# First batches of a fused attention and expert kernel: loads, constants and the first shift rows in another order

## The edit

The loads at the start come in another order (wk, x and context of batch 0, wq, bq, bk, x of batch 1, wv, bv, context of batch 1, wo and the rest), and one semaphore for all of them becomes four. Batch 0 is normalized and its keys are made before the product bv Wo, which PE now does at the end of step 1. The residual sums of batches 0 and 1 follow it, and the third and fourth loads wait for them. The constant rows of `k_stack` move from POOL to DVE, where all constant rows of a buffer are written together, at the end of steps 1 and 2. The shift rows of batches 0 and 1 are issued one step earlier on SP, behind the load. ACT's two stores of zeros move to the end of step 2. In the routing, three events of DVE become drains or a later place in DVE's order; at the start of the experts an event becomes a drain (neither is shown below).

```diff
@@ -300,12 +302,8 @@
-                for dst, src in ((wq_sb[:], wq_t), (wk_raw, wk_t), (wv_raw, wv_t), (wo_sb[:], wo_t), (router_sb[:], router_t)):
-                    sp.dma_start(dst, src.rearrange("(k p) n -> p k n", p=P)).then_inc(s_w, 16)
-                for dst, src in ((bq_sb, bq), (bk_sb, bk), (bv_sb, bv)):
-                    sp.dma_start(dst[:], src).then_inc(s_w, 16)
-                sp.dma_start(out_bias[:], bo.rearrange("(o d) -> o d", o=1).to_broadcast([TOK, D])).then_inc(s_w, 16)
-                sp.dma_start(router_bias[:], router_b.rearrange("(o d) -> o d", o=1).to_broadcast([TOK, EXPERTS])).then_inc(s_w, 16)
+                def columns_in(dst, src, arrived):
+                    sp.dma_start(dst, src.rearrange("(k p) n -> p k n", p=P)).then_inc(arrived, 16)
@@ -316,17 +314,13 @@
                     c = r - 2 - LAG["peaked"]
-                    if looped or 0 <= c < BATCH:
...
-                        b = c % NB
-                        if c == 0 and not looped:
-                            sp.wait_ge(s_late, N_LATE)
-                        sp.wait_ge(S["max_t"], st.value(c + 1))
-                        sp.dma_start(q_stack[b][SHIFT_ROW:SHIFT_ROW + 1].rearrange("o p k e t -> o (p k e) t").bitcast(F32),
-                                     neg_max_t[b][:].bitcast(F32)).then_inc(s_shift[b], 16)
+                    if looped or 1 < c < BATCH:
+                        shift_row(st, c)
                     second_half(st, r - 4, first_b)
-                    if looped or r < BATCH:
+                    if looped or 0 < r < BATCH:
                         load(st)
+                    if not looped and r in (5, 6):
+                        shift_row(st, r - 5)
                     c = r - 3 - LAG["output"]
@@ -334,12 +328,23 @@
                     first_half(st, r - 3, first_a)
...
+                def shift_row(st, c):
+
+                    b = c % NB
+                    if c == 0 and st.i is None:
+                        sp.wait_ge(s_late, N_LATE)
+                    sp.wait_ge(S["max_t"], st.value(c + 1))
+                    sp.dma_start(q_stack[b][SHIFT_ROW:SHIFT_ROW + 1].rearrange("o p k e t -> o (p k e) t").bitcast(F32),
+                                 neg_max_t[b][:].bitcast(F32)).then_inc(s_shift[b], 16)
...
                 def load(st):
                     r = st.base
                     b, row = r % NB, st.value(r)
                     if r >= NB:
                         sp.wait_ge(S["ctx_l"], st.value(r - NB + 1))
+                        if r in (NB, NB + 1) and st.i is None:
+                            sp.wait_ge(S["resid"], r - NB + 1)
@@ -402,8 +407,19 @@
-                for r in range(2):
-                    step(Step(sp, r, None, {}))
+                columns_in(wk_raw, wk_t, s_wk)
+                load(Step(sp, 0, None, {}))
+                columns_in(wq_sb[:], wq_t, s_w)
+                for dst, src in ((bq_sb, bq), (bk_sb, bk)):
+                    sp.dma_start(dst[:], src).then_inc(s_w, 16)
+                sp.dma_start(x_in[1][:], x[TOK:2 * TOK, :]).then_inc(s_x_in[1], 16)
+                columns_in(wv_raw, wv_t, s_wv)
+                sp.dma_start(bv_sb[:], bv).then_inc(s_wv, 16)
+                sp.dma_start(ctx_in[1][:], ctx_t[1].rearrange("k p n -> p k n")).then_inc(s_ctx_in[1], 16)
+                columns_in(wo_sb[:], wo_t, s_wo)
+                sp.dma_start(out_bias[:], bo.rearrange("(o d) -> o d", o=1).to_broadcast([TOK, D])).then_inc(s_wo, 16)
+                columns_in(router_sb[:], router_t, s_wo)
+                sp.dma_start(router_bias[:], router_b.rearrange("(o d) -> o d", o=1).to_broadcast([TOK, EXPERTS])).then_inc(s_wo, 16)
@@ -469,6 +484,10 @@
+                def residual(st):
+                    nc.gpsimd.tensor_tensor(x1[:, bass.ds(st.row("prepare"), 1), :].rearrange("p o d -> p (o d)"), x_in[st.buf("prepare")][:], out_bias[:],
+                                            ALU.add).then_inc(S["resid"], 1)
@@ -476,11 +495,10 @@
                         st.after_dma(s_x_in, "prepare", 16)
-                        nc.gpsimd.tensor_tensor(x1[:, bass.ds(st.row("prepare"), 1), :].rearrange("p o d -> p (o d)"), x_in[b][:], out_bias[:],
-                                                ALU.add).then_inc(S["resid"], 1)
+                        if st.base > 1:
+                            residual(st)
@@ -500,6 +518,10 @@
+                    if st.i is None and st.base == 1:
+                        pool.wait_ge(S["on_b"], 1)
+                        residual(Step(pool, 0, None, {}))
+                        residual(st)
@@ -519,18 +541,10 @@
-                    if st.i is None and st.base < NB:
-
-                        pool.drain()
-                        nc.gpsimd.memset(k_stack[st.base][SHIFT_ROW:P].bitcast(F32), 1.0).then_inc(s_late, 1)
-                        pool.drain()
@@ -564,13 +578,13 @@
-                act.dma_start(tag_table[0:SLOTS, :].rearrange("(p r) c -> p (r c)", p=ZERO_PARTS), zeros[0:ZERO_PARTS, :]).then_inc(s_zero, 16)
-                act.dma_start(token_rows[0:1, :].rearrange("o (p n) -> (o p) n", p=2), zeros[0:2, :]).then_inc(s_zero, 16)
@@ -614,6 +628,9 @@
                     values(st, 1, turn[0], "values")
+                    if st.i is None and st.base == 2:
+                        act.dma_start(tag_table[0:SLOTS, :].rearrange("(p r) c -> p (r c)", p=ZERO_PARTS), zeros[0:ZERO_PARTS, :]).then_inc(s_zero, 16)
+                        act.dma_start(token_rows[0:1, :].rearrange("o (p n) -> (o p) n", p=2), zeros[0:2, :]).then_inc(s_zero, 16)
@@ -625,28 +642,6 @@
-                dve.wait_ge(s_w, 16 * 10)
...
-                dve.drain()
-                nc.vector.tensor_tensor(q_bias[:], q_scale[:].unsqueeze(1).to_broadcast([P, KD, 2]),
-                                        bq_sb[:].unsqueeze(2).to_broadcast([P, KD, 2]), ALU.mult).then_inc(s_const, 1)
-                nc.vector.tensor_copy(wk_h[:], wk_raw).then_inc(S["on_a"], 1)
-                nc.vector.tensor_copy(wv_h[:], wv_raw).then_inc(S["on_a"], 1)
-                dve.wait_ge(S["on_a"], 2)
-                nc.vector.tensor_tensor(wk_l[:], wk_raw, wk_h[:].bitcast(F32), ALU.subtract).then_inc(s_const, 1)
-                nc.vector.tensor_tensor(wv_l[:], wv_raw, wv_h[:].bitcast(F32), ALU.subtract).then_inc(s_const, 1)
-                nc.vector.tensor_copy(bv_cols[:], bv_sb[:].unsqueeze(2).to_broadcast([P, KD, TOK])).then_inc(s_const, 1)
-
-                dve.wait_ge(S["on_a"], 3)
-                nc.vector.tensor_tensor(out_bias[:], turn[0][0:TOK, 0:D], out_bias[:], ALU.add).then_inc(S["on_b"], 1)
-
@@ -655,6 +650,11 @@
+                def constant_rows(b):
+                    nc.vector.memset(k_stack[b][SHIFT_ROW:P].bitcast(F32), 1.0).then_inc(s_late, 1)
+                    nc.vector.memset(q_stack[b][SHIFT_ROW:P].bitcast(F32), 0.0).then_inc(s_late, 1)
+                    nc.vector.memset(v_ones[b][:, :, :, DH:TILE_V], 1.0).then_inc(s_late, 1)
@@ -663,6 +663,29 @@
+                stats_in(Step(dve, 0, None, {}))
+                dve.wait_ge(s_wk, 16)
+                nc.vector.tensor_copy(wk_h[:], wk_raw).then_inc(S["on_a"], 1)
...
+                nc.vector.tensor_scalar(place_bit[:], place_no[:], DH, None, ALU.bitwise_and)
+                dve.wait_ge(S["on_a"], 1)
+                nc.vector.tensor_tensor(wk_l[:], wk_raw, wk_h[:].bitcast(F32), ALU.subtract).then_inc(s_const, 1)
...
+                dve.wait_ge(s_w, 16 * 3)
+                dve.drain()
+                nc.vector.tensor_tensor(q_bias[:], q_scale[:].unsqueeze(1).to_broadcast([P, KD, 2]),
+                                        bq_sb[:].unsqueeze(2).to_broadcast([P, KD, 2]), ALU.mult).then_inc(s_const, 1)
+                stats_in(Step(dve, 1, None, {}))
+                dve.wait_ge(s_wv, 32)
+                nc.vector.tensor_copy(wv_h[:], wv_raw).then_inc(S["on_a"], 1)
+                nc.vector.tensor_copy(bv_cols[:], bv_sb[:].unsqueeze(2).to_broadcast([P, KD, TOK])).then_inc(S["on_a"], 1)
+                dve.wait_ge(S["on_a"], 2)
+                nc.vector.tensor_tensor(wv_l[:], wv_raw, wv_h[:].bitcast(F32), ALU.subtract).then_inc(S["on_a"], 1)
                 def choose(st):
@@ -733,7 +755,10 @@
-                    stats_in(st)
+                    if st.i is not None or st.base > 2:
+                        stats_in(st)
+                    if st.i is None and st.base == 1:
+                        dve.wait_ge(s_const, N_CONST)
@@ -785,24 +810,26 @@
-                    if st.i is None and st.base < 2:
-
-                        for b in range(NB):
-                            part, value = ((q_stack[b][SHIFT_ROW:P].bitcast(F32), 0.0), (v_ones[b][:, :, :, DH:TILE_V], 1.0))[st.base]
-                            nc.vector.memset(part, value).then_inc(s_late, 1)
+                    if st.i is None and st.base == 1:
+                        stats_in(Step(dve, 2, None, {}))
+                        dve.wait_ge(S["on_a"], 5)
```

(99 more changed lines are left out.)

## What the kernel has to compute

```python
def reference(x, ctx, ...):            # x (32, 100, 256), ctx (32, 361, 256), float32
    q = (layernorm(x) @ Wq.T + bq)     # 16 heads of 16
    k, v = ctx @ Wk.T + bk, ctx @ Wv.T + bv
    attn = softmax(einsum('bqhd,bkhd->bhqk', q, k) / 4)
    x = x + (attn @ v) @ Wo.T + bo
    y = layernorm(x)
    # 16 experts, top 2 by y @ router.T + router_b, capacity 500 tokens each, in order of token
    # out of each expert: gelu(y @ w1[e] + b1[e]) @ w2[e] + b2[e], weighted by the gate
    return x + experts(y)
```

## Where the time went without the edit

| | before |
|---|---|
| median of 3 runs | 1033.47 us (1033.26 to 1039.06) |
| the profiled execution | 1038.96 us, its span 1037.2 us |
| mean granted clock of TensorE, share of full speed | 0.958 |
| PE busy | 924.9 us (89%) |
| DVE busy | 672.7 us (65%) |
| ACT busy | 591.4 us (57%) |
| POOL busy | 623.1 us (60%) |

### One profiled run, no edit

One profiled execution on the slowest core, in us unless ns is written; L12 is line 12 of the kernel. 1 busy time (PEld: TensorE's weight loads), 2 busy tenths in 40 slices (PEclk: granted clock), 3 DMA queues, 4 the chain that ended last, 5 costly groups with the idle time before them and its releaser, 6 DMA issues. The chain is left out here.

```text
span 1037.2 us, 24985 instructions
## 1 busy us (share of the span) xinstructions
PE 924.9 (89%) x8740; PEld 820.9 (79%) x8740; DVE 672.7 (65%) x1729; ACT 591.4 (57%) x1317; POOL 623.1 (60%) x669
## 2 busy tenths in 40 slices
PE   2659999999999999999999844999999999999993
PEld 1558888888888888888887723999888898989892
DVE  3336778787878787877877633665566665566641
ACT  1436667677776767676765532555555555545551
POOL 4835666666666666676652335267666666666645
PEclk9879999999999999999999865999999999999997
DMA  4455556565656566666544215256555565555533
GB/s 121 121 140 132 147 133 153 131 156 130 153 134 156 128 151 134 151 146 139 138 110 102 65 56 143 70 131 161 135 130 129 128 147 149 140 136 125 132 65 40
DMA packets 120044, 131.98 MB, mean 127 GB/s; under 512 B 47634, under 2 KB 101573, under 8 KB 120002
## 3 DMA queue, kind: packets, MB, share of 16 engines
q1 hardware_dynamic: 79036, 110.89, 42.0%
q0 software_dynamic: 37312, 17.19, 10.4%
q10 hardware_dynamic: 3654, 3.34, 1.1%
HBM read 60.30 MB, written 15.37 MB: 73 GB/s over the span
## 5 line engine op out<-in xcount | busy, mean ns | idle before, releaser
L656 DVE TENSOR_REDUCE neg_max<-peak_ps 100x1 f32<-100x362 f32 x512 | 259.4, 527 | 115.8 <-PE peak_ps L868 111.8
L543 ACT ACTIVATE probs<-score_ps 120x400 f32<-120x400 f32 (+1 forms) x384 | 191.0, 508 | 94.5 <-PE score_ps L848 92.1
L868 PE MATMUL peak_ps<-k_all,q_stack 96*100 96x362 f32 x512 | 183.0, 364 | 8.9 <-DVE neg_max L656 7.6
L1259 ACT ACTIVATE hidden<-hid_ps,b_sb 128x500 f32<-128x500 f32 x128 | 86.7, 678 | 167.9 <-PE hid_ps L1198 143.7
L848 PE MATMUL score_ps<-q_stack,k_all 128*120 128x200 f32 (+1 forms) x768 | 157.4, 288 | 13.6 <-DMA q_stack<-neg_max_t 13.0
L848 PEld LDWEIGHTS score_ps<-q_stack,k_all 128*120 128x120 f32 (+1 forms) x768 | 122.3, 186 | 38.4 <-issue 29.9
L1380 POOL DMA_INDIRECT out_x<-rows_out,token x64 | 140.1, 2190 | 18.9 <-issue 18.9
L1336 DVE TENSOR_TENSOR hid_l<-hidden,hid_h 128x500 fp32r<-128x500 f32 x128 | 86.0, 672 | 29.4 <-ACT hid_h L1261 29.1
L1392 POOL DMA_INDIRECT rows_in<-token_rows,index x64 | 92.2, 1441 | 18.1 <-issue 18.1
L868 PEld LDWEIGHTS peak_ps<-k_all,q_stack 96*100 96x100 f32 x512 | 86.1, 169 | 16.3 <-DVE neg_max L656 14.6
L1214 PE MATMUL out_ps<-w,hid_h 128*125 128x256 f32 x512 | 94.5, 282 | 3.2 <-DVE hid_l L1336 3.2
(11 more groups left out here) (151 smaller groups left out, 2073.2 us busy)
## 6 DMA issues: line engine op xcount, KB each, us to landing
x_all<-in_w SPq DMA_DIRECT2D x16, 1024.0 KB
w_raw<-in_w SPq DMA_DIRECT2D x16, 1024.0 KB, 5.3
q_stack<-q_hl SPq DMA_DIRECT2D x256, 50.0 KB, 3.5
ctx_in<-in_ctx_t SPq DMA_DIRECT2D x32, 362.0 KB, 5.5
k_all<-k_h SPq DMA_DIRECT2D x128, 90.5 KB, 3.4
k_all<-k_l SPq DMA_DIRECT2D x128, 90.5 KB, 2.3
k_all<-k_all SPq DMA_DIRECT2D x64, 181.0 KB, 2.6
q_stack<-q_stack SPq DMA_DIRECT2D x64, 100.0 KB, 2.1
```

Source lines behind the costliest of these rows:

```text
L543: nc.scalar.activation(probs[u % RING][0:n, :], score_ps[u % 2][0:n, 0:4 * TOK], ACT.Exp).then_inc(S[f"exp{u}"], 1)
L656: nc.vector.tensor_reduce(neg_max[b][:, h:h + 1], peak_bank(b, h + (h > 1))[0:TOK, 0:KEYS_EVEN], AXIS_X, ALU.max, negate=True).then_inc(S[ ...
L868: mm(peak_bank(b, h + (h > 1))[0:TOK, 0:KEYS_EVEN], q_stack[b][0:PART_ROWS, p, t, e, :], k_stack[b][0:PART_ROWS, p, t, :], start=True, sto ...
L1259: nc.scalar.activation(hidden[f % 2][:], hid_ps[f % 2][:, 0:CAPACITY], ACT.Gelu, bias=b1_sb[p][:, f:f + 1]).then_inc(T[f"gelu{f}"], 1)
```

## On the chip

New time over old: 1.0034, so close to no change.

| | before | after |
|---|---|---|
| median of 20 runs each | 1036.34 us | 1040.47 us |
| the profiled execution, its span | 1038.96 us, 1037.2 us | 1041.92 us, 1040.1 us |
| granted clock of TensorE in it | 0.958 | 0.953 |

The changed kernel is slower: ratio 1.0034, 95% interval 1.0018 to 1.0049, some 3.5 us or a third of a percent, where 15.3 us less were forecast. One run of 1832.94 and one of 1078.74 us, which the ratio leaves out, are among the 20.

The account below looks back on a forecast made before the run. PE, running a batch every 16 to 17 us, was taken as the bound after a start held by loads and SP's queue. First scores 14.3 us earlier plus the 1.04 us wait made 15.3 us: 1018.5 us, range 1013 to 1025.

Parts of the forecast that it names:

- The loads and the keys: Start: with batch 0's loads in front, keys at about 10 us instead of 21.59, first copy at 23.4 instead of 27.68.
- The new wait for the residual: Start, SP queue: holds the third load and the first copies behind it until 22.7 us, costing q copies some 4 us.
- The first scores: PE, batch 0: shift row out at about 50.8 us, scores at about 53.2 instead of 67.54, 14.3 us earlier.
- A batch that starts earlier should end the whole program earlier by as much: Loop after the first 70 us: PE runs a batch every 16 to 17 us, so the start's gain reaches the end.
- The 1.04 us wait for the second shift row goes too: PE, second shift row: its 1.04 us wait vanishes, bringing the sum to 15.3 us.
- Fewer semaphores in the routing: DVE routing: counted with the constant rows moved to DVE as the rest, put at zero.
- The rival that was named: DVE's constant rows, about 14 us, delay first maxima to near 60 us; with late loads, 1031 us; no separate chance given.

## Afterwards

### Why the prediction was wrong

The prediction said 1018.5 us, 15.3 us less on a time of 1033.5 (which would be 1018.2); measured was a ratio of 1.0034, some 3.5 us more. The start did win time: at batch 2 the changed kernel was 12.1 us ahead. Two losses of about the same size took it back, and more; with either one removed the kernel was faster than before.

One is a single `dve.drain()` in the routing, which runs once per batch and lengthened the loop's period from 16.85 to 17.13 us. With an event's wait in its place and all else of the change kept, the ratio was 0.9965 (interval 0.9941 to 0.9989), and with the new routing alone in the old kernel it was 1.0106 (1.0071 to 1.0142). The other is that PE's wait for the first shift row moved on to batch 2, where it cost 10 us of the lead. With the shift rows of all batches issued behind the load, and the drain kept, the ratio was 0.9966 (0.9944 to 0.9988). With both taken back it was 0.9910 (0.9881 to 0.9938), 10.8 us less than before: even then over 4 us short of the forecast.

- **The loads and the keys.** Forecast: keys at about 10 us, low part of k done at about 22, first copy at 23.4. Measured 9.54, 22.33 and 23.87. Right. The new wait for the residual was priced at some 4 us of head start for the copies of q. No run leaves it out, but the trace fits: the first copy of k's low part went out at 27.69, 5.4 us after that part was done, where before the two were 0.03 us apart (33.52 and 33.49). The load that waits is that of batch 3, the fourth and not the third.
- **The first scores.** Forecast 53.2 us, measured 56.67. The shift row went out nearly as forecast (51.91 against 50.8). What was mis-sized was its landing, 4.8 us from issue to the first matmul instead of the 2.4 of before: now it is issued 0.5 us behind a context load of 362 KB, where before it came 1.1 us behind a copy of 181 KB. No run was made for this alone, but two others bear it out. With both losses taken back the row again went out 0.5 us behind the load and took 4.3 us. With only the routing put back its maxima came late, so that it went out 4.4 us behind the load, and it took 1.9 us.
- **"A batch that starts earlier should end the whole program earlier by as much."** This step failed. It needs that nothing on the way stays at its old time, and SP's queue did. The change moved the shift rows of batches 0 and 1 by hand; that of batch 2 is issued in the loop and stayed behind 10 copies. In the kernel before, PE stood still for 10.31 us at batch 0 while the queue went on, and batch 2's row went out at 98.47 us, right when its maxima were there (98.45). In the changed kernel PE came 12.1 us earlier and the queue only 5.5: the row went out at 92.97 with its maxima there at 86.3. PE waited 6.54 us and then ran at a granted clock of 0.50, 1.2 GHz, over the next seven microseconds, and the lead fell from 12.1 to 2.0 us within one batch. With that row issued behind the load it went out at 85.36, PE waited 1.78 us, and at batch 3 the kernel was still 8.5 us ahead. The prediction had the SP queue as the bound for the first shift row and did not follow it for the next two.
- **"The 1.04 us wait for the second shift row goes too."** It did, but the queue paid: moved in front of other copies, the row held the whole queue from 67.2 to 70.65 us until its maxima came.
- **Fewer semaphores in the routing, put at zero.** This step failed too, and is the loop's whole loss. It gave no reason, and it looked at what was removed and not at the drain that was put in. A wait for an event already past costs no time that the trace shows; a drain right behind a maximum holds DVE until that maximum is through. The operation behind it starts 0.62 us after the maximum's start instead of 0.45, and everything up to the next maxima moves 0.18 us, in a chain for which PE waits. In two steps of three it moves DVE's tag, a product of two SBUF tensors, under a subtraction of POOL, and the tag takes 0.52 us instead of 0.16; in one of these two the next maxima follow 0.54 us later than before. Together the period rose from 16.85 to 17.13 us: 0.27 us times 28 batches is 7.6 us, and from batch 3 to the last one the kernel went from 2.0 us ahead to 5.8 behind.
- **The rival that was named**, constant rows on DVE ending near 60 us, did not come to pass: they end at 37.7 us. They do hold PE for 3.07 us at the first maxima, which the prediction had at nothing.

The Trainium skill bears on both parts of the drain's cost. "VectorE: DVE Perf Modes", section "The DRAIN you can't avoid", says that in a chain of eight copies a semaphore after each one cost nothing extra. No run here leaves both the semaphore and the drain out, so this is not tested by itself; what the traces show is the other side, that the next operation starts 0.45 us behind the maximum's start where only an event's wait stands between them, and 0.62 us where an explicit drain does. "SBUF — State Buffer", section "SBUF: two separate sides", says that a VectorE operation with two SBUF inputs and a GpSimd operation that reads SBUF hold their shared ports exclusively, and that the later one waits for the whole of the earlier. The trace agrees in that the delayed tag ends only with POOL's subtraction, 0.01 to 0.03 us behind it, in each of the steps where POOL began first.

After the attention phase the profiled executions differ by up to 4 us (from the last maxima to the end of the span 450.0 us before, 447.2 after, 447.1 with the routing put back, 450.9 with all shift rows moved). The last three run the same code in that phase, so no edit explains a difference of this size between single executions; its cause was not looked into.

### What to carry to other kernels

A drain and a wait for an event that has already passed do not cost the same. Where a wait is replaced by a drain to free a semaphore, check it on the engine whose chain the bound engine waits for, above all when it runs once per loop step. When a stall at the start is shortened, follow the queue behind it for several rounds: the stall may have been what let the queue catch up, and the same wait turns up at the next round whose order was left alone. Two losses that hide a gain are found by following one event per batch through both traces: a jump is a stall, a slope is a longer step.

### What the runs showed of the hardware

- A wait of 6.54 us by PE was followed by some 7 us at a granted clock of 0.50. At the same place a wait of 2.46 us was followed by none (1.00 in both stretches; the kernel with both losses taken back), but one of 1.78 us, with only the shift rows moved, was followed by 0.50 from 91 to 97 us. The length of the wait alone does not tell.
- A DVE operation of two SBUF inputs and 100x2 elements took 0.52 us instead of 0.16 when POOL had begun a 0.61 us subtraction 0.11 us earlier, and 0.16 us when it started 0.07 us ahead of it. A shift of 0.18 us in a chain cost 0.54 us in that step.
- An operation behind a 0.53 us reduction starts 0.45 us after the reduction's start when a wait for an event already past stands between them; with an explicit drain between them, 0.62 us.
- A copy of 6.2 KB, from issue to the matmul that waits for it, took 4.8 us when it was issued 0.5 us behind a 362 KB load in the same queue, 1.9 us when it was issued 4.4 us behind the load, and 2.4 us when it was issued 1.1 us behind a copy of 181 KB.
